# One queue for the opening loads, and a new order of the vector and scalar work in the first phase

### What does this kernel compute?

```python
def _layernorm(x, axis=-1, eps=1e-05):
    m = jnp.mean(x, axis=axis, keepdims=True)
    v = jnp.var(x, axis=axis, keepdims=True)
    return (x - m) / jnp.sqrt(v + eps)

def _L0_xattn_ref(hidden_states, memory_tokens, memory_mask):
    scores = jnp.einsum('bsd,bmd->bsm', hidden_states, memory_tokens) * scale   # scale = 256 ** -0.5
    scores = jnp.where(memory_mask[:, None, :], scores, -1e30)
    attn = jax.nn.softmax(scores, axis=-1)
    readout = jnp.einsum('bsm,bmd->bsd', attn, memory_tokens)
    return jnp.where(jnp.any(memory_mask, axis=-1)[:, None, None], readout, 0.0)

x = x + _L0_xattn_ref(_layernorm(x), ctx_2048, mask)
x = x + _L0_ffn_ref(_layernorm(x), ...)     # multi-head attention (weights w_attn here), then experts
x = x + _L1_xattn_ref(_layernorm(x), ...)
x = x + _L1_ffn_ref(_layernorm(x), ...)
```

### Which lines change?

All loads of the first phase but the small vector go into SyncE's queue, in the order x of groups 0 and 1, ctxT of group 0, the mask, x of groups 2 and 3, weights 0, the rest of ctxT, then ctx and weights 1 as before. The first group of x is one transfer of four tiles and no longer two of two. ScalarE makes the high part of weights 0 before the first exponentials and that of weights 1 where that of weights 0 was. VectorE takes the maxima of group 0 before the statistics of group 3, makes the low part of weights 0 before the maxima of group 1, and takes the statistics of group 1 for the next phase after the last addition.

```diff
--- before.py
+++ after.py
@@ -187,7 +187,7 @@
         bank = [ctx.enter_context(nc.psum_tensor(f"a_bank{i}", [P, GW], F32)) for i in range(8)]
         xT_ps, sc_ps, pT_ps, av_ps = bank[0:2], bank[2:4], bank[6:8], bank[4:6]
 
-        x_half, x_in = sem("x_half"), [sem(f"x_in{g}") for g in range(GROUPS)]
+        x_in = [sem(f"x_in{g}") for g in range(GROUPS)]
 
         ctx_in, ctxT_in = ([sem(f"{n}{g}") for g in range(2)] for n in ("ctx_in", "ctxT_in"))
         mask_in, ln1_in = sem("mask_in"), sem("ln1_in")
@@ -202,29 +202,30 @@
             tiles = slice(g * GROUP, (g + 1) * GROUP)
             sp.dma_start(e.X[:, tiles], ins["x"][tiles].rearrange("b p d -> p b d")).then_inc(x_in[g], 16)
 
-        def sp_x_first(sp):
-
-
-            for n, half in enumerate((x_half, x_in[0])):
-                tiles = slice(2 * n, 2 * n + 2)
-                sp.dma_start(e.X[:, tiles], ins["x"][tiles].rearrange("b p d -> p b d")).then_inc(half, 16)
-
         def sp_ctx(sp, g):
             tiles = slice(g * GROUP, (g + 1) * GROUP)
             sp.dma_start(ctxn[:, tiles], ins["ctx"][tiles].rearrange("b p d -> p b d")).then_inc(ctx_in[min(g, 1)], 16)
 
+        def sp_ctxT(sp, g):
+            cols = slice(g * GW, (g + 1) * GW)
+            sp.dma_start(ctxT[:, :, cols], ins["ctxT"][:, cols].rearrange("(k p) t -> p k t", p=P)).then_inc(ctxT_in[min(g, 1)], 16)
+
         def sp_weights(sp, n):
             sp.dma_start(w.raw[:, n:n + 1], ins["w_attn"][:, n:n + 1]).then_inc(w_in[n], 16)
 
         with nc.Block() as block:
             @block.sync
             def _(sp):
-                sp_x_first(sp)
+                sp_x(sp, 0)
                 sp_x(sp, 1)
+                sp_ctxT(sp, 0)
+                sp.dma_start(mask8[:], ins["mask"].rearrange("b m -> (b m)").partition_broadcast(P)).then_inc(mask_in, 16)
                 sp_x(sp, 2)
                 sp_x(sp, 3)
+                sp_weights(sp, 0)
+                for g in range(1, GROUPS):
+                    sp_ctxT(sp, g)
                 sp_ctx(sp, 0)
-                sp_weights(sp, 0)
                 sp_ctx(sp, 1)
                 sp_weights(sp, 1)
                 sp_ctx(sp, 2)
@@ -289,14 +290,11 @@
 
             @block.scalar
             def _(act):
-                act.dma_start(mask8[:], ins["mask"].rearrange("b m -> (b m)").partition_broadcast(P)).then_inc(mask_in, 16)
-                for g in range(GROUPS):
-                    cols = slice(g * GW, (g + 1) * GW)
-                    act.dma_start(ctxT[:, :, cols], ins["ctxT"][:, cols].rearrange("(k p) t -> p k t", p=P)).then_inc(ctxT_in[min(g, 1)], 16)
                 act.dma_start(w.ln1[:], ins["ln1"]).then_inc(ln1_in, 16)
                 act_xn(act, 0)
                 act_lnT(act, 0)
                 act_xn(act, 1)
+                act_weights(act, 0)
                 act_exp(act, 0)
                 act_lnT(act, 1)
                 act_pT(act, 0)
@@ -305,11 +303,10 @@
                 act_lnT(act, 2)
                 act_pT(act, 1)
                 act_xn(act, 3)
-                act_weights(act, 0)
+                act_weights(act, 1)
                 act_lnT(act, 3)
                 act_exp(act, 2)
                 act_pT(act, 2)
-                act_weights(act, 1)
                 act_exp(act, 3)
                 act.wait_ge(x_turned, 3)
                 act_pT(act, 3)
@@ -389,11 +386,8 @@
             def _(ve):
 
                 def first(g):
-                    if g == 0:
-                        ve.wait_ge(x_half, 16)
-                        group_statistics(ve, gn, e.X, range(2))
                     ve.wait_ge(x_in[g], 16)
-                    gn.link(ve, group_statistics(ve, gn, e.X, range(2, GROUP) if g == 0 else group_tiles(g)))
+                    gn.link(ve, group_statistics(ve, gn, e.X, group_tiles(g)))
                     gn.aggregate(ve, group_tiles(g))
 
                 def maxima(g):
@@ -426,23 +420,23 @@
                 first(1)
                 gn.invert(ve, group_tiles(1))
                 first(2)
+                maxima(0)
                 first(3)
-                maxima(0)
                 gn.invert(ve, range(2 * GROUP, BATCHES))
+                weights(0)
                 maxima(1)
                 finish(0)
                 maxima(2)
                 gn.link(ve, group_statistics(ve, gn, e.X, group_tiles(0)))
                 gn.aggregate(ve, group_tiles(0))
                 gn.invert(ve, group_tiles(0))
-                weights(0)
                 finish(1)
                 maxima(3)
                 gn.invert_rms(ve, group_tiles(0))
-                group_statistics(ve, gn, e.X, group_tiles(1))
                 finish(2)
                 weights(1)
                 finish(3)
+                group_statistics(ve, gn, e.X, group_tiles(1))
                 gn.ve_low(ve, w, 0, xT_ps)
```

### Where does the old version spend its time?

The page is one execution under the profiler, slowest core; times in us unless marked ns, Lnnn a source line. Parts: engine busy times, 40 slices in busy tenths (PEclk is TensorE's granted clock), DMA queues, the critical chain, the costliest instruction groups (busy, mean ns, idle before and its releaser), DMA issues. The chain is left out here.

```text
span 1516.1 us, 25794 instructions
## 1 busy us (share of the span) xinstructions
PE 1425.4 (94%) x9260; PEld 1264.1 (83%) x9260; DVE 851.5 (56%) x1661; ACT 716.4 (47%) x1985; POOL 645.5 (43%) x522
## 2 busy tenths in 40 slices
PE   5799999999999987999999999998799999888997
PEld 4699999989999976888888888885699998767886
DVE  5734333343345775534434444458677778678885
ACT  5555445445454454322222222235577777643443
POOL 0133421421233540465373737331466666534553
PEclk9899999999999999999999999999899999999999
DMA  6202010010000002323132323500111111000000
GB/s 229 108 1 84 1 57 1 1 47 11 1 1 1 2 1 74 87 63 115 63 114 62 104 73 118 174 28 22 35 36 36 35 35 36 15 1 8 14 14 21
DMA packets 37032, 73.19 MB, mean 48 GB/s; under 512 B 7012, under 2 KB 13476, under 8 KB 35400
## 3 DMA queue, kind: packets, MB, share of 16 engines
q1 hardware_dynamic: 35272, 69.16, 14.9%
q10 hardware_dynamic: 1664, 2.76, 0.6%
HBM read 61.27 MB, written 2.24 MB: 42 GB/s over the span
## 5 line engine op out<-in xcount | busy, mean ns | idle before, releaser
L1273 POOL TENSOR_TENSOR in_lo<-inner,in_hi 128x512 fp32r<-128x512 f32 x100 | 129.2, 1292 | 237.1 <-ACT in_hi L1212 237.1
L1207 ACT ACTIVATE m_bank<-m_bank 128x512 f32<-128x512 f32 x100 | 58.1, 582 | 293.1 <-PE m_bank L968 293.0
L1246 DVE TENSOR_TENSOR gated<-m_bank,spread_cw 128x512 f32<-128x512 f32 x100 | 69.1, 691 | 213.9 <-ACT m_bank L1207 210.4
L737 POOL TENSOR_TENSOR b_prob<-b_prob,b_rec 128x512 f32<-128x512 f32 x64 | 66.6, 1041 | 254.3 <-DVE b_rec L700 254.3
L966 PE MATMUL m_bank<-m_hT_hi,m_hi 128*128 128x512 f32 x400 | 159.4, 398 | 0.9 <-DVE gated L1246 0.9
L967 PE MATMUL m_bank<-m_hT_lo,m_hi 128*128 128x512 f32 x400 | 158.8, 397 | 0.0
L968 PE MATMUL m_bank<-m_hT_hi,m_lo 128*128 128x512 f32 x400 | 158.6, 396 | 0.0
L635 ACT ACTIVATE b_prob<-b_prob,b_nmax 128x128 f32<-128x128 f32 x256 | 99.2, 389 | 79.5 <-DVE b_nmax L694 79.5
L966 PE MATMUL m_bank<-m_hi,in_hi 128*128 128x256 f32 x400 | 112.2, 281 | 0.0
L966 PE MATMUL b_ring<-hT_hi,w_hi 128*128 128x512 f32 x256 | 106.8, 417 | 5.2 <-PEq L219 2.7
L967 PE MATMUL m_bank<-m_lo,in_hi 128*128 128x256 f32 x400 | 111.6, 279 | 0.0
(11 more groups left out here) (308 smaller groups left out, 4298.8 us busy)
## 6 DMA issues: line engine op xcount, KB each, us to landing
spread_cw<-cw_rows SPq DMA_DIRECT2D x104, 128.0 KB, 3.0
w_raw<-in_w_attn SPq DMA_DIRECT2D x8, 1024.0 KB, 5.9
t_swapped<-t_straight SPq DMA_DIRECT2D x128, 64.0 KB, 2.0
m_raw<-in_w_moe SPq DMA_DIRECT2D x20, 384.0 KB, 3.8
spread_cw<-cw_rows SPq DMA_DIRECT2D x16, 224.0 KB, 2.9
fw_raw<-in_w_ffn SPq DMA_DIRECT2D x1, 3072.0 KB, 10.0
spread_cw<-cw_rows SPq DMA_DIRECT2D x16, 192.0 KB, 2.8
spread_cw<-cw_rows SPq DMA_DIRECT2D x16, 160.0 KB, 2.7
```

Of the source, the lines that this page charges most:

```text
L737: pool.tensor_tensor(prob[:, h], prob[:, h], over_groups(rec[:, j % 2, h]), ALU.mult).then_inc(norm_done, 1)
L1207: act.activation(g_ps[i % 2][:], g_ps[i % 2][:], ACT.Silu).then_inc(silu_done, 1)
L1246: ve.tensor_tensor(gated[:, par], g_ps[par][:], spread_cw[:, j], ALU.mult).then_inc(gated_done, 1)
L1273: pool.tensor_tensor(in_lo[:, i % RING], inner[:, i % 2], in_hi[:, i % RING].bitcast(F32), ALU.subtract).then_inc(in_lod, 1)
```

### What were the times without the change?

| | before |
|---|---|
| median of 3 runs | 1517.43 us (1515.65 to 1518.69) |
| profiled execution, its own time | 1518.22 us |
| span of its profile | 1516.1 us |
| TensorE busy | 1425.4 us, 94% of the span |
| VectorE / ScalarE / GpSimd busy | 851.5 / 716.4 / 645.5 us |
| first matmul of the next phase starts | 55.85 us |

### What did the forecast say?

No engine alone bounds the first 56 us: first the tiles of x, then mostly VectorE's list. Terms 2.4 + 2.3 + 0.9 - 1.4 + 1.0 = 5.2 us gave 1512.2; predicted 1512.0 us, between 1508.5 and 1515.5.

### Did it help?

New time over old: 0.9945, so faster.

The changed kernel took 1512.35 us at the median, the kernel before 1519.01 us in the same comparison; the ratio is 0.9945 (95% interval 0.9930 to 0.9959), so 8.4 us less by the ratio (6.2 to 10.6) and 6.7 us by the medians. It is faster. One of the eight executions of the kernel before took 2035.26 us; the ratio leaves it out, and without it that kernel's median is 1518.69.

The account below looks back on a forecast made before the run.

Parts of the forecast that it names:

- The loads: Front of the first phase: first group of x lands near 6.3 us, its statistics end at 7.8 instead of 10.2, 2.4 us earlier.
- The mask and ctxT of group 0 then land by about 9 us, ahead of their use.: Front of the phase: both land in time; one queue has shown rates near 380 GB/s, so no later load should bind.
- The low part of weights 0: End of phase: moved before the maxima of group 1, it leaves the path to the addition at 40.45, gaining 2.3 us.
- Earlier maxima and a tighter middle: Middle of the first phase: together they bring some 1 us, entered as 1.0 us in the sum.
- The statistics: End of phase: leaving the stretch before the third addition gains about 0.9 us; standing before the low part at 54.12 costs 1.4.
- The clock: Last readouts: they take 3.4 to 3.6 us each at the lower clock; no term of its own in the sum.
- The way to the other side: Late rest of ctxT for second scores and 1.9 us ScalarE hold-up eat the front's gain plus 3 us, giving 1518.5 us.

### Why was the prediction right?

Main cause: the change takes about 5 us out of the opening's path in two places, and a higher clock brings the rest. First, x lands at 4.93 us instead of 6.10 and 9.46, since it is one transfer and no second queue moves the mask and ctxT beside it; with the new loads alone the kernel took 1516.27 against 1519.6 us, 3.3 us less. Second, the low part of weights 0 (2.28 us of VectorE) no longer stands ahead of the second addition; with the parts of the weights alone at their old places the next phase started at 51.31 us instead of 48.44, in one trace. The new lists alone, on the old loads, brought 0.1 to 0.5 us at an equal clock: they pay only once the loads are there. At an equal mean clock of 0.983 the whole change is worth 5.6 us by three or four executions of each kernel (1511.93 against 1517.57 us), and 4.8 us by a line through all executions.

Third, the clock. The mean granted clock was 0.9834 against 0.9805, worth some 3 of the ratio's 8.4 us. That waits of TensorE can cost this much is shown: with TensorE merely kept busy in three waits of the kernel before, loads and lists untouched, the kernel took 3.0 us less at a mean clock of 0.9841. That the changed kernel's higher clock comes from its shorter waits is argued and not shown: over their first 60 us the profiled executions of before and after were granted 0.89 and 0.91, which explains only 0.001 of the 0.003.

The closeness of the hit (1512.0 predicted, 1512.35 measured) is in part luck. The forecast was a gain of 5.4 us from a median of 1517.43 us; the same kernel took 1519.01 us in the comparison and 1519.6 in later ones. The measured gain was 6.7 us by the medians and 8.4 by the ratio. A start some 1.6 us too low and a clock left out of the sum offset each other. The measured gain does lie among those that the range allowed (1.9 to 8.9 us).

Point by point, the prediction of 1512.0 us:

- The loads, put at 2.4 us by a first group that lands at 6.3 us. The mechanism held and the landing was earlier still, 4.93 us. The lead at the first normalisation was 3.9 us, and what the loads alone brought in the end was 3.3.
- "The mask and ctxT of group 0 then land by about 9 us, ahead of their use." This step failed. The queue moved 131 GB/s between 7 and 8 us and 160 between 8 and 9, where it had moved 364 between 5 and 6. The mask, 2 KB copied to each of 128 partitions, landed near 10.5 us (9.5 to 10.6 in all traces with these loads), the first scores waited 0.58 us for it, and GpSimd's work on it, now beside the second group's chain, stretched a VectorE step from 0.17 to 1.55 us. That cost 0.7 us of the lead. By the Trainium skill, page "SBUF — State Buffer", section "Who interferes with whom", VectorE and GpSimd share one port pair as a lock, a tensor_scalar on VectorE can need it, and whoever comes second is blocked fully. The traces agree: the step ended with GpSimd at 12.44 and 12.42 us here, at 11.42 and 11.40 with the weights put back, and took 0.17 us where the mask came earlier; statistics of VectorE under the same GpSimd work kept their 0.75 us in the kernel before.
- The low part of weights 0, put at 2.3 us: 2.2 us by the leads (4.0 to 6.2), and 2.2 again with the weights put back. Its counterpart was put at nothing in the sum: the high part, now ahead of the first exponentials, holds them from 17.3 to 18.43 us, 1.1 us.
- Earlier maxima and a tighter middle, put at 1.0 us: 0.9 us by the leads (3.1 at the second normalisation, 4.0 at the first addition). That is the net of some 2 us from the maxima and the 1.1 us of the high part.
- The statistics, put at 0.9 gained and 1.4 lost: 1.3 and 1.3 by the leads. With them put back alone the kernel took 1509.7 us, no different from the changed one, and its next phase started at 48.79 us. The move is a wash.
- The clock was in the prediction only as the reason for readouts of 3.4 to 3.6 us, taken as they were. That they could go back to 1.97 us, and that the mean clock would rise by 0.003, was left out of the sum; this term was mis-sized at zero and is worth about 3 us. The fourth readout's 1.97 us is not sure either: behind the same wait it took 3.65 and 3.75 us in two other traces. The gain was forecast at 5.4 us for the start of the next phase and the end alike. It was 7.4 at the phase, where the sum missed the earlier x and the fourth readout, and the spans kept 5.5.
- The way to the other side, the rest of ctxT late for the second scores and weights 0 ahead of the first exponentials: the first did not happen, the second scores followed the transposed exponentials and the bias matmul without a wait (21.30 us). The second is real, but the order of the queue keeps it to 1.1 us. With the new lists on the old loads ScalarE waited for them until 22.10 us and the exponentials started 1.8 us later than before; with both, the high part starts at 16.63 us, right behind the normalisation.

By the Trainium skill, page "TensorE: Matmul & The Clock Gate", Part 1, the array's lower rate is the default and activity releases it. The kernel with the filled waits agrees: 1.00 from 40 to 60 us, where the kernel before had 0.76 and 0.73.

What stays open: where the changed kernel gained its clock, and why the new lists alone raised the mean clock to 0.9836 although their trace's first 56 us were granted 0.90 as before. The clock of single executions is known only as a mean, and one trace of each kernel does not show it. The new loads were not taken apart either, but for the mask: what the one queue, its order and the uncut first transfer each bring is not measured.

### What carries over to other kernels?

At a start that hangs on one tensor, put it first in the only queue that moves anything, and look at what every other transfer, however small, does to its landing. Moving work to where a queue's order does not yet bring its data gives nothing; loads and lists have to be moved together. Judge changes of 0.3% beside the mean granted clock of the executions, since a wait in which TensorE idles can be paid for twice: by itself and by slower matmuls behind it.

### What was not expected of the hardware?

A transfer of 256 KB in a second queue put off the landing of the first 512 KB from 4.93 us (4.76 to 5.63 in four traces) to 7.08 us; over the two microseconds from 4 the two queues together moved 226 and 306 GB/s, the one queue alone 383 and 364.

The same wait of TensorE, 2.31 or 2.32 us between the same matmuls, was followed by a readout of 1.97 us in the changed kernel's trace, and of 3.65 and 3.75 us in those of the new lists alone and of the mask in ScalarE's queue. One trace of such a stretch is therefore uncertain by 1.7 us at the readout and by 1.4 at the addition behind it. The second scores differ in the same way: 1.95, 2.69, 3.28 and 3.62 us for the same 16 matmuls in the traces of the statistics put back, the change, the kernel before and the new loads alone.
